# An adaLN block with a state-space scan and 64 experts: another order of the kernel's beginning, and the last output in halves

### Which function is being tuned?

```python
# x [16, 256, 128]; c [16, 128]; 64 experts of width 64, 8 chosen for each token
mod = (silu(c) @ wmod).reshape(16, 6, 1, 128)        # sa, ca, ga, sb, cb, gb
ga, gb = (sign(g) * maximum(abs(g), 0.25) for g in (ga, gb))   # sign(0) = 1
h = layernorm(x) * (1 + ca) + sa

# state space
A = -softplus(A_log); B = h @ WB.T + bB; Delta = softplus(h @ Wd.T + bd)
dA = exp(A * Delta)
dB = (dA - 1) / (A + 1e-6) * B
Ct = concat([1, cumprod(dA, axis=1)[:, :-1]])
s = cumsum(dB / (Ct + 1e-6), axis=1)
x = x + ga * ((Ct * (Ct * s)) @ Wo.T + bo)

# experts
h = layernorm(x) * (1 + cb) + sb
aff = h @ centroids.T
idx = top_k(aff + expert_biases, 8)
w = sigmoid(aff[idx]); w = w / (sum(w) + 1e-8)       # cw: w put at idx, 0 elsewhere
y = silu(h @ Ws_up) @ Ws_down + sum_e cw[e] * (silu(h @ W_up[e]) @ W_down[e])
out = x + gb * y
```

### Which lines change?

The loads of `c` and `wmod` are issued earlier and on two queues, and the small loads get semaphores of their own. VectorE's order in the beginning is another one: the first tokens' moments ahead of the modulation, the second tokens' deviations ahead of the rates, the second step size interleaved with the first decay, the second state in pieces between the first weighings. Some intermediate results go to PSUM in place of SBUF (`W(12)`, the scan's sum, the step size). TensorE gets transposes of the identity into a bank that nobody reads (`keep_busy`), in the counts that `BUSY` lists. The weights of chunks 1 to 4 of the first group are spread by matmuls and copied by ScalarE; only the pairs from `FIRST` on go through DRAM. Half of the split of W_down stands ahead of the router. The last group's output is scaled, transposed, added and stored in two halves, on two queues.

```diff
+        BUSY = (12, 2, 3, 1, 3, 2, 34, 0, 22, 2, 6, 14)
...
+            sync.dma_start(wmod_sb[:], wmod).then_inc(wmod_in, 16)
             for h in range(2):
                 sync.dma_start(wk[h * N:(h + 1) * N, 0:1], A_log.rearrange("(n o) -> n o", o=1)).then_inc(A_in, 16)
-            sync.dma_start(c_sb[:], c).then_inc(c_in, 16)
-            sync.dma_start(wmod_sb[:], wmod).then_inc(wmod_in, 16)
+            sync.dma_start(x_sb[:, 1], x_v[1]).then_inc(x_in[1], 16)
             sync.dma_start(WB_sb[:], WB).then_inc(WB_in, 16)
-            sync.dma_start(Wd_sb[:], Wd.rearrange("o d -> d o")).then_inc(WB_in, 16)
-            sync.dma_start(x_sb[:, 1], x_v[1]).then_inc(x_in[1], 16)
+            sync.dma_start(Wd_sb[:], Wd.rearrange("o d -> d o")).then_inc(Wd_in, 16)
             sync.dma_start(bd_sb[:], bd.rearrange("(o n) -> o n", o=1).broadcast_to([P, 1])).then_inc(bd_in, 16)
             for h in range(2):
-                sync.dma_start(bB_sb[h * N:(h + 1) * N, :], bB.rearrange("(n o) -> n o", o=1)).then_inc(vec_in, 16)
+                sync.dma_start(bB_sb[h * N:(h + 1) * N, :], bB.rearrange("(n o) -> n o", o=1)).then_inc(bB_in, 16)
...
-                if q == 0:
+                if q == (FIRST if isinstance(g, int) and g == 0 else 0):
...
+            for q in range(FIRST, PAIRS):
...
+            sync.wait_ge(out_ready, G + 1)
+            sync.dma_start(out_v[G - 1, :, 0:TL // 2], out_sb[:, 0:TL // 2]).then_inc(out_done, 16)
+            sync.wait_ge(out_done, 16 * (G + 2))
...
+            def split_down(k):
+
+                pool.wait_ge(dw_hi, k + 1)
+                c0 = k * PIECE
+                nc.gpsimd.tensor_tensor(down_lo[:, c0:c0 + PIECE, :], stage[:, k].rearrange("p (c m) -> p c m", m=P),
+                                        down_hi[:, c0:c0 + PIECE, :].bitcast(fp32), ALU.subtract).then_inc(dw_lo, 1)
+
+            for k in range(NP // 2):
+                split_down(k)
...
+            def finish_last(g):
+                act.wait_ge(down_done, chunks(g, NC - 1))
+                for half in range(2):
+                    cols = slice(half * S, (half + 1) * S)
+                    nc.scalar.activation(fT[:, cols], down_ps[:, cols], ACT.Copy, scale=mod_of(GB, g, half)).then_inc(f_done, 1)
+                act.wait_ge(out_ready, g + 3)
+                act.dma_start(out_v[g, :, TL // 2:TL], out_sb[:, TL // 2:TL]).then_inc(out_done, 16)
+
+            def spread_first(ch, bank):
+                act.wait_ge(first_ps, ch)
+                q, place = (ch - 1) // PAIR, (ch - 1) % PAIR
+                nc.scalar.copy(cw_b[:, q, place * GT:(place + 1) * GT], bank[:]).then_inc(first_done, 1)
...
+            act.dma_start(c_sb[:], c).then_inc(c_in, 16)
+            act.wait_ge(ident_done, 2)
+            nc.scalar.activation(table[:], minus_one[:], ACT.Silu)
+            act.wait_ge(c_in, 16)
+            nc.scalar.activation(cs_sb[:], c_sb[:], ACT.Silu).then_inc(cs_done, 1)
...
-            rates(1, down_ps)
+            for k in range(NP // 2):
+                split_down(k)
             normalise2(0)
             norm2(0)
             router(0, up_ps[3])
             hand_over_tokens(0)
+            for k in range(NP // 2, NP):
+                split_down(k)
             silu_part(0, 0)
             shared_hi(0)
-            silu_part(0, 1)
-            silu_part(0, 2)
+            for ch in range(1, 4):
+                silu_part(0, ch)
+            spread_first(1, Q_ps)
             hand_over_weights(0, up_ps[3])
-            for k in range(NP):
-                split_down(k)
-            for ch in range(3, LAG):
+            spread_first(2, T_ps)
+            spread_first(3, Q_ps)
+            silu_part(0, 4)
+            spread_first(4, T_ps)
+            for ch in range(5, LAG):
                 silu_part(0, ch)
...
+            def state_c_and_out(g):
+
+                settle()
+                link(nc.vector.tensor_tensor(dB[:], dB[:], V1, ALU.mult))
+                nc.vector.tensor_tensor_scan(V1, dB[:], zeros[:], 0.0, ALU.add, ALU.add).then_inc(sum_done, 1)
                 dve.wait_ge(sum_done, g + 1)
-                nc.vector.tensor_tensor(s_sum[:], s_sum[:], Ct[:], ALU.mult).then_inc(ss_done, 1)
+                nc.vector.tensor_tensor(V1, V1, Ct[:], ALU.mult).then_inc(ss_done, 1)
                 dve.wait_ge(ss_done, g + 1)
-                nc.vector.tensor_tensor(y_sb[:], s_sum[:], Ct[:], ALU.mult).then_inc(y_done, 1)
+                nc.vector.tensor_tensor(y_sb[:], V1, Ct[:], ALU.mult).then_inc(y_done, 1)
...
+                if isinstance(g, int) and g == 0 and q < FIRST:
+                    dve.wait_ge(first_done, ch)
+                elif place == 0:
+                    dve.wait_ge(cw_in[q % SLOTS], 32 * (PAIRS // SLOTS * g + q // SLOTS + (0 if q % SLOTS < FIRST else 1)))
...
+                link(nc.vector.tensor_scalar(W(12), A_sb[:], SSM_EPS, None, ALU.add))
+                link(nc.vector.reciprocal(W(12), W(12)))
+                nc.vector.tensor_copy(rA[:], W(12))
+                dve.wait_ge(bB_in, 32)
+                nc.vector.tensor_tensor(bBr[:], bB_sb[:], W(12), ALU.mult).then_inc(rates_done, 1)
...
+            def decay_and_next_step_size():
+
+                size, total, twice = (up_ps[2][:, i * TL:(i + 1) * TL] for i in (1, 2, 3))
+                dve.wait_ge(delta_ps, 1)
+                link(nc.vector.tensor_scalar(V1, Q_ps[:, S:2 * S], A2[:, 0:1], V_LEAST, ALU.mult, ALU.max))
+                link(nc.vector.tensor_scalar(n_sb[:], V1, MAGIC, None, ALU.add))
+                d = mark(nc.vector.scalar_tensor_tensor(V1, n_sb[:], -MAGIC, V1, ALU.add, ALU.subtract))
+                v = mark(nc.vector.tensor_scalar(V2.bitcast(i32), n_sb[:], 127 - MAGIC, MANT, ALU.add, ALU.mult))
+                after(d)
+                d = mark(nc.vector.tensor_scalar(p_sb[:], V1, EXP2_C[5], EXP2_C[4], ALU.mult, ALU.add))
+                after(d)
+                d = mark(nc.vector.tensor_tensor(p_sb[:], p_sb[:], V1, ALU.mult))
+                dve.wait_ge(sps_done, 2)
+                dve.wait_ge(z_done, 2)
+                z = mark(nc.vector.scalar_tensor_tensor(total, size, 1.0, sp[:, 2], ALU.add, ALU.add))
+                after(d)
+                d = mark(nc.vector.scalar_tensor_tensor(p_sb[:], p_sb[:], EXP2_C[3], V1, ALU.add, ALU.mult))
+                after(z)
+                z = mark(nc.vector.scalar_tensor_tensor(total, sp[:, 2], -EULER / 2, total, ALU.mult, ALU.add))
...
             dve.sem_inc(out_ready, 1)
             dve.wait_ge(ident_done, 3)
-            dve.wait_ge(csT_ps, 1)
-            nc.vector.tensor_copy(cs_T[:], Q_ps[:, 0:BATCH]).then_inc(csT_done, 1)
             dve.wait_ge(x_in[0], 16)
             moments1_a(0)
             moments1_b(0)
+            dve.wait_ge(csT_ps, 1)
+            nc.vector.tensor_copy(cs_T[:], Q_ps[:, 0:BATCH]).then_inc(csT_done, 1)
             settle()
             dve.wait_ge(A_in, 32)
             rates_and_deviations1()
-            dve.wait_ge(wT_ps, 1)
-            nc.vector.tensor_copy(WB_T[:], up_ps[0][:, 0:N]).then_inc(wT_done, 1)
             dve.wait_ge(mod_ps, 1)
             m = Q_ps[:, 0:6 * BATCH].rearrange("p (r b) -> p r b", b=BATCH)
             link(nc.vector.tensor_copy(mod[:, 0:6], m))
             dve.wait_ge(x_in[1], 16)
             moments1_a(1)
             moments1_b(1)
-            rates_and_step_size()
+            dve.wait_ge(wT_ps, 1)
+            nc.vector.tensor_copy(WB_T[:], up_ps[0][:, 0:N]).then_inc(wT_done, 1)
             dve.wait_ge(xn1_done, TL)
             deviations1_a(1)
             deviations1_b(1)
-            decay_a(0)
-            decay_b(0)
-            decay_c1(0)
-            decay_c2(0)
-            decay_d1(0)
-            decay_d2(0)
-            state_a(0, up_ps[3])
-            state_b1(0)
-            state_b2(0)
-            state_c(0)
-            state_out(0)
-            step_size_a(1)
-            step_size_b(1)
-            step_size_c(1)
+            rates_and_step_size()
+            decay_and_next_step_size()
+            state_c_and_out(0)
+            dve.wait_ge(y_done, 1)
+            decay_a(1, down_ps)
+            decay_rest(1)
             residual1(0)
             moments2_a(0)
             moments2_b(0)
             deviations2_a(0)
             deviations2_b(0)
             deviations2_c(0)
-            decay_a(1, down_ps)
-            decay_b(1)
+            dve.wait_ge(ln2_done, 1)
+            decay_b(1, False)
             decay_c1(1)
             decay_c2(1)
             decay_d1(1)
             sigmoid_over2(0)
             router_sum(0)
             router_scale(0)
+            shared_lo(0)
+            decay_d2(1)
+            weigh(0, 1)
+            state_a(1, down_ps)
+            weigh(0, 2)
+            state_b1(1)
+            dve.sem_inc(rate_read, 1)
+            state_b2(1)
+            weigh(0, 3)
+            state_c_and_out(1)
+            for ch in range(4, WEIGH + TURN):
+                weigh(0, ch)
```

(174 more changed lines are left out.)

28 lines of the change are left out of this document (6 added, 22 removed).

### What did one profiled run look like?

The page is one execution under the profiler, slowest core; times in us unless marked ns, Lnnn a source line. Parts: engine busy times, 40 slices in busy tenths (PEclk is TensorE's granted clock), DMA queues, the critical chain, the costliest instruction groups (busy, mean ns, idle before and its releaser), DMA issues.

```text
span 483.1 us, 9087 instructions
## 1 busy us (share of the span) xinstructions
PE 438.2 (91%) x1992; PEld 340.8 (71%) x1992; DVE 392.2 (81%) x1134; ACT 374.5 (78%) x742; POOL 362.7 (75%) x293
## 2 busy tenths in 40 slices
PE   2534639999999999999999999999999999999996
PEld 2322427877787787777787778778777778878884
DVE  3698886789889998999989998999898986955451
ACT  1543448987888888978898789888897889889883
POOL 0540188678797778887877888787877798979995
PEclk9999969999999999999999999999999999999999
DMA  8931088654986298746985497629964697569940
GB/s 185 229 111 56 2 184 178 182 138 100 230 194 180 66 214 188 202 114 149 209 195 142 111 233 197 173 55 226 214 172 104 159 238 195 138 149 232 236 116 22
DMA packets 45704, 77.53 MB, mean 160 GB/s; under 512 B 14560, under 2 KB 29168, under 8 KB 45680
## 3 DMA queue, kind: packets, MB, share of 16 engines
q1 hardware_dynamic: 40992, 75.95, 65.5%
q10 hardware_dynamic: 4688, 1.31, 1.2%
HBM read 74.10 MB, written 3.15 MB: 160 GB/s over the span
## 4 chain that ended last, share of the span: by engine, by line
PE 86%; DVE 8%; DMA 1%; issue 1%; ACT 1%; SPq 1%; POOL 1%; POOLq 0%; ACTq 0%; DVEq 0%
PE down_ps L1276 13%; PE down_ps L1279 12%; PE up_ps L1262 12%; PE down_ps L1277 12%; PE up_ps L1263 12%; PE up_ps L1266 12%; PE T_ps L1175 3%; PE Q_ps L1230 2%; DMA Wd_sb<-in_L_attn_Wd 1%; PE Q_ps L1215 1%; DVE s_sum L784 1%; PE T_ps L1188 1%; PE Q_ps L1175 1%; PE Q_ps L1205 1%; PE Q_ps L1196 1%
## 5 line engine op out<-in xcount | busy, mean ns | idle before, releaser
L404 POOL TENSOR_TENSOR g_lo<-g_ring,g_hi 128x512 fp32r<-128x512 f32 x256 | 329.4, 1313 | 63.7 <-ACT g_hi L518 60.8
L897 DVE TENSOR_TENSOR g_ring<-up_ps,cw_b 128x512 f32<-128x512 f32 x256 | 169.3, 684 | 50.4 <-ACT up_ps L506 28.5
L518 ACT CAST g_hi<-g_ring 128x512 fp32r<-128x512 f32 x256 | 156.9, 614 | 19.6 <-PE down_ps L1279 14.4
L506 ACT ACTIVATE up_ps<-up_ps 128x512 f32<-128x512 f32 x256 | 149.8, 585 | 9.9 <-PE up_ps L1266 7.7
L1262 PE MATMUL up_ps<-h_hi,up_lo 128*128 128x512 f32 x249 | 100.5, 403 | 7.5 <-DVE g_ring L897 7.5
L1276 PE MATMUL down_ps<-g_hi,down_lo 128*128 128x512 f32 x256 | 106.7, 417 | 0.0
L1279 PE MATMUL down_ps<-g_lo,down_hi 128*128 128x512 f32 x256 | 101.3, 396 | 0.4 <-POOL g_lo L404 0.3
L1277 PE MATMUL down_ps<-g_hi,down_hi 128*128 128x512 f32 x256 | 101.4, 396 | 0.0
L1263 PE MATMUL up_ps<-h_hi,up_hi 128*128 128x512 f32 x249 | 100.1, 402 | 0.0
L1266 PE MATMUL up_ps<-h_lo,up_hi 128*128 128x512 f32 x249 | 99.8, 401 | 0.0
L1262 PEld LDWEIGHTS up_ps<-h_hi,up_lo 128*128 128x128 f32 x249 | 47.7, 191 | 20.5 <-DVE g_ring L897 8.4
(11 more groups left out here) (225 smaller groups left out, 496.0 us busy)
## 6 DMA issues: line engine op xcount, KB each, us to landing
cw_b<-cw_d SPq DMA_DIRECT2D x256, 256.0 KB, 4.5
stage<-in_L_ffn_W_down SPq DMA_DIRECT2D x4, 512.0 KB, 3.6
out<-out_sb SPq DMA_DIRECT2D x8, 256.0 KB, 4.1
x_sb<-in_L_attn_x SPq DMA_DIRECT2D x7, 256.0 KB, 5.9
stage<-in_L_ffn_W_up ACTq DMA_DIRECT2D x4, 256.0 KB, 6.5
stage<-in_L_ffn_W_up SPq DMA_DIRECT2D x4, 256.0 KB, 4.4
cw_d<-cw_T SPq DMA_DIRECT2D x16, 64.0 KB, 2.1
wmod_sb<-in_L_wmod SPq DMA_DIRECT2D x1, 384.0 KB, 5.0
```

The source lines that it names most:

```text
L404: nc.gpsimd.tensor_tensor(g_lo[:, half_slot(ch)], g_ring[:, place_of(ch)], g_hi[:, half_slot(ch)].bitcast(fp32), ALU.subtract).then_inc(lo ...
L506: nc.scalar.activation(up_ps[slot(ch)][:], up_ps[slot(ch)][:], ACT.Silu).then_inc(s_done, 1)
L518: nc.scalar.copy(g_hi[:, half_slot(ch)], g_ring[:, place_of(ch)]).then_inc(hi_done, 1)
L897: nc.vector.tensor_tensor(g_ring[:, place_of(ch)], up_ps[slot(ch)][:], cw_b[:, q % SLOTS, place * GT:(place + 1) * GT], ALU.mult).then_inc ...
```

### How fast was the old version?

| what | value |
|---|---|
| time, median of 3 runs | 485.95 us (483.79 to 487.18) |
| profiled execution: its own time, its span | 484.87 us, 483.1 us |
| TensorE matmul busy in the span | 438.2 us (91%) |
| VectorE, ScalarE, GpSimd busy | 392.2, 374.5, 362.7 us |
| TensorE busy from 90 to 466 us | 376.0 of 376.0 us |
| TensorE busy from 0 to 70 us | 29.94 us |
| first-group router's weights written by VectorE, from | 57.45 us, for 0.60 us |
| last VectorE operation, from | 479.64 us, for 0.69 us |

### Did it help?

Faster: a run takes 3.2% less time than it did.

The changed kernel takes 469.75 us (median of 4 runs, 468.81 to 470.88) against 485.56 us (4 runs, 483.79 to 487.18): a ratio of 0.9679, 95% interval 0.9656 to 0.9703. The profiled execution took 470.64 us, with a span of 468.8 us, 14.3 us less than the 483.1 us of before.

What follows compares the result with a forecast made beforehand. TensorE was taken as full and the limit from about 74 us on, so only the beginning and end could move. Terms 9 + 4 + 1 + 1 = 15 us gave 471 us; predicted 470.5 us, range 463 to 477.5.

Steps and rivals of the forecast that it cites:

- output in halves: At the kernel's end: the halved output saves about 1 us.
- router's weights earlier: Start of the kernel, loads through early TensorE steps: the router's weights should be ready about 9 us earlier.
- behind the router, to the first chunks: After the router: TensorE-spread weights, earlier split halves and weighing between state steps bring chunk 5 about 4 us nearer.
- granted clock at the first chunks: From 70 to 74 us the granted clock was 0.50, 2 us lost; 1 us of it counted as gain.
- Loads: At the start: modulation no longer queues behind the small Wd load, first tokens' moments run meanwhile; 2.5 us.
- Deviations and rates: Early VectorE chain: second tokens' deviations move into a wait for ScalarE, 1.8 us; bBr falls from 2.03 to about 0.4 us.
- The state's chain: First state on VectorE: s_sum in PSUM falls from 2.39 to about 0.4 us; interleaved second step size gives 1.8 us back.
- TensorE's early steps: TensorE before the router's weights: with idle transposes ahead of the four transposes, 3 us saved over all early steps.
- The feared loss: Idle transposes ahead of needed matmuls and spreads delaying chunk 5's stored weights turn saved waits into others: 17 us lost, 488 us.

### Why the prediction came out, and which of its terms did not

**The main cause.** The kernel is 15.8 us faster because TensorE's full stretch begins earlier; the first down matmul moved from 71.77 to 59.30 us. With the three parts behind the router undone together (weights of the first chunks by way of DRAM, the split of W_down late, the second state ahead of the weighings) the kernel took 474.71 us, still 10.9 us under the 485.56 us of before. So about two thirds of the gain belong to the rest of the change, above all to the shorter chain up to the router's weights (cw): in that run they came at 50.41 us and before at 57.45 us, which is 7.0 of the 9.1 us between the two profiled spans, and the output in halves gives 0.9 us. The other 5 us are the spread weights and the early split, and both are needed: with the weights back in DRAM the kernel took 474.61 us, with the split back in its place 476.50 us. Part of these 5 us is TensorE's rate: with the weights back in DRAM it stood idle for 7.28 us ahead of the first chunks, and its 512-column matmuls were then 0.43 us apart and not 0.23 us. The six ahead of the first down matmul took 2.76 us; 0.23 us apart they would take 1.4 us, so the rate makes about 1.4 us there (an estimate).

The steps ahead of the router's weights were not undone one by one. Their sizes below are read from one profile of each kernel, and the same code can differ there by 0.8 us from execution to execution.

**The sum was right, its terms less so.** 471 us was worked out and 469.75 us measured. That they lie so close is partly luck: the first term was 2.6 us too large and the second 2.1 us too small. The four terms, against the profiled executions:

| term | forecast | measured |
|---|---|---|
| router's weights earlier | 9 us | 6.4 us |
| behind the router, to the first chunks | 4 us | 6.1 us |
| granted clock at the first chunks | 1 us | not separated; 0.8 us from the first down matmul to the last |
| output in halves | 1 us | 1.0 us |

**Loads: right.** 2.5 us were forecast for taking the small Wd load out of the chain and running the first moments meanwhile; the first scaled tokens (h1T) start 2.6 us earlier, at 11.41 us. Without the idle transposes they start at 11.76 us, so about 2.2 us of it are the loads.

**Deviations and rates: right.** Moving the second tokens' deviations into a wait and shortening bBr, the product of a bias and a rate of 128x1 elements, were put at about 3.4 us; between h1T and the first decay the chain lost 3.8 us, with bBr at 0.15 us in place of 2.02 us. Whether bBr is short because of PSUM or because GpSimd happens to be idle then (from 14.97 to 21.18 us) was not separated.

**The state's chain: wrong.** The step said that the scan's sum (s_sum), moved to PSUM, would save 2 us here and the interleaved step size would take 1.8 us back. In fact the stretch from the first decay to the state's output (y_sb) grew, from 11.87 to 12.56 us. The wait behind GpSimd was not removed but handed on: GpSimd now splits W_up without a break from 22.58 to 32.6 us, and the two scans that read two SBUF tensors ran in it, the scan of the running product of the decays (Ct) for 2.20 us (0.68 before) and the sum scan for 1.46 us (0.75 before). With GpSimd held until the first state's scans were done they took 0.69 and 0.70 us, and y_sb came 2.3 us sooner after the Ct scan; the time, 469.30 us, can't be told from 469.75 us. The Trainium skill, page "SBUF — State Buffer", section "Who interferes with whom", says that a VectorE instruction with two SBUF inputs contends with a GpSimd instruction that reads SBUF; the scans of 2.20 and 0.69 us agree. By that rule the products moved to PSUM are safe and the scans, whose inputs were left in SBUF, are not; the product at 30.54 us took 0.44 us with GpSimd still at work.

**TensorE's early steps: wrong.** 3 us were taken for the idle transposes making the early matmuls twice as fast. In the profiled execution the eight affinity matmuls took 1.97 us, as without any idle transposes, at a granted clock of 0.55, its lower level (1.2 GHz) for most of that stretch; from y_sb to cw 0.7 us were saved in all. Without the transposes cw came at 52.07 us, 1.0 us later, and the kernel took 470.26 us: nothing that the times can tell from 469.75 us. The first chunks run at the full rate either way. What raised it was not separated: without the idle transposes 12 up matmuls stood ahead, then 0.80 us without work, and the next ran at the full rate; in the kernel before 9 stood there, then 1.99 us without work, and the next were still 0.43 us apart.

**Behind the router: right in kind, too small.** The forecast named the second state and the split of W_down as what held the first chunks, and expected 4 us from spread weights, earlier splits and interleaved weighings together. The measured 6.1 us come from the spread weights and the split: with all three undone the stretch from the router's weights to the first down matmul was 13.75 us, against 14.32 us before and 8.24 us changed. The interleaving gave nothing that the times show: with the second state back ahead of all weighings the kernel took 469.98 us. What the forecast missed is that two products of the second state also stood behind GpSimd, 2.38 and 2.44 us that are gone when the split is over at 51 us.

**The feared loss did not happen.** The idle transposes in TensorE's order and the later storing of the weights were given up to 17 us of loss. Chunk 5 does wait for DRAM, 1.15 us at 62.20 us, but that is 9.4 us earlier than the 71.64 us of before. The fear was right in kind: the copy that the stores wait for starts 2.9 us after cw (53.98 us) and before 1.4 us after it, and the chain of waits now runs through the stored weights up to 66.60 us.

### What carries over to other kernels?

When two delays run beside each other, undo them together as well as singly: 4.9 us for one, 6.8 us for the other and 5.0 us for both with a third say that here neither gave anything without the other, and that single figures don't add up. On a serial VectorE chain, look at every step that reads two SBUF tensors while GpSimd works; here, moving one of them out of the way passed the wait on to the next that stood in GpSimd's stretch. Look also at TensorE's rate behind a wait: here a late first chunk cost the wait and, behind it, matmuls 0.43 us apart. Before putting idle matmuls in front of work, look whether real work stands dense there already, and check the rate by the distance of the matmuls.

### What did the runs show of the hardware?

The rate of TensorE in the beginning varies from execution to execution of the same code. Up to the router, the kernel with the second state put back ahead of all weighings is the changed kernel; its windows and timeline of that stretch:

```profile
40.00:44.00 4.00, 2.65 (x18) 1.98 (x18) 2.79 (x10) 2.80 (x7) 0.00 (x0) 1.00 0.00 0
```

```profile
41.37 1.11 PE L1336 MATMUL Q_ps<-cent_T,h2T 128*128 128x64 f32 x8 [0.44 <-ACT h2T L444]
```

The affinities took 1.11 us at a granted clock of 1.00, and 1.97 us at 0.55 in the changed kernel's own profile, and cw came at 50.28 us and not at 51.06 us. So a difference of 0.8 us ahead of the router can't be read from one profile of each kernel.

The granted clock of the profile doesn't tell the rate in the beginning. In the kernel before, the windows and the timeline show:

```profile
58.00:62.00 4.00, 3.10 (x8) 2.14 (x8) 3.87 (x9) 3.17 (x5) 1.77 (x1) 1.00 0.17 33
```

```profile
59.45 0.63 PE L1266 MATMUL up_ps<-h_lo,up_hi 128*128 128x512 f32 x1
59.88 0.63 PE L1262 MATMUL up_ps<-h_hi,up_lo 128*128 128x512 f32 x1
60.30 0.63 PE L1263 MATMUL up_ps<-h_hi,up_hi 128*128 128x512 f32 x1
```

512-column matmuls 0.42 to 0.43 us apart, the pace of the stretch with 0.50 behind it, under a granted clock of 1.00; in the full stretch they are 0.23 us apart. In the run without idle transposes the granted clock reads 1.00 throughout, though the up matmuls were 0.43 us apart up to 51.4 us. The Trainium skill, page "TensorE: Matmul & The Clock Gate", section "What's actually happening", calls 1.2 GHz the default from which activity releases the engine; these rows agree, if the record shows 1.00 until a first change is noted. The same page, section "Seeing it yourself", warns that the trace's events of the clock can be unreliable, and these rows agree with that too.
